# An attention block on one core: where the opening's small vector work, the residual sums and one transpose stand in the queues

## The chip, the cores and the metric

One core of one Trainium2 chip runs the whole program. The metric is the time of one execution on the device in microseconds (us). The engines are TensorE (PE; PEld is its weight load), VectorE (DVE), ScalarE (ACT), GpSimd (POOL) and SyncE (SP, which here only issues transfers). Each engine works through its own list of instructions in order and meets the others at semaphores.

## What is computed

x has the shape (4, 512, 128): four batches of 512 tokens with 128 features. Cut to what matters:

```python
xn = layernorm(x)                                   # over the 128 features
xa = ln(xn, g1, b1)
attn = window_attention(xa)    # 16 heads of 8, windows of 128 tokens: own and previous window, banded, softmax
ssm  = linear_attention(xa)    # 16 heads, phi = elu + 1.0001, causal in chunks of 128, with a running state
x1   = xn + (attn @ Wp_a + ssm @ Wo_s + biases) @ Wo + bo
blk  = x1 + gelu(ln(x1, gm, bm) @ W1 + b1m) @ W2 + b2m
ffn  = fake_fp8(xn) @ fake_fp8(weight).T + bias     # per-tensor scale from the largest absolute value
out  = x + blk + ffn
```

## The kernel before, in words

**Tiles and steps.** A batch b has N = 4 units of 128 tokens, so there are 16 units; "unit 14" is b=3, m=2. The window attention of a unit is cut into tiles by heads: two for m=0, four for each other m, NT = 14 to a batch and NTILE = 56 in all. The four lists of PE, ACT, DVE and POOL are written out over the same step counter s, from -LEAD = -7 to END = 57. In step s PE forms the transposed scores of tile s (`exp_scores`), the scores for the row maxima of tile s + 7 (`max_scores`), the output products of tile s - 2 (`window_out`), and at fixed steps the linear attention's scores and products (`lin_scores`, `lin_out`). ACT takes exponentials (`exp_tile`) and copies linear scores (`copy_lin`); POOL zeroes what lies outside the band (`mask_exp`, `mask_lin`); DVE forms row maxima (`top`), which are split into two bf16 parts, turned by PE (`turn_maxima`), copied by ACT (`maxima_copied`) and brought by SP into slots of the q stack (`load_maxima`), so that the next product subtracts them.

**Splitting.** q and k are kept as three bf16 parts (high by ACT, rest by DVE, middle and low by POOL's `split`), and SP copies them to interleaved rows of `stacks` (`stack_part`): six transfers for each of QA, KA (window) and QS, KS (linear). `max_scores(0)` waits for all twelve of QA and KA.

**Buffers.** PSUM has two-deep rings `sc`, `acc` and `misc`: the use number u of a ring waits until number u - 2 is drained.

**The opening** (before the step loop). DVE, lines 1525 to 1576: statistics and inverse root of batch 0; statistics of the others; `window_rest` of KA and QA; biases; `elu_begin`/`elu_end` of QS and KS; `head_of` (L1555), the own masks `own` (L1557, L1564) that `states` multiplies the key-value products with, `eps_col`, `mask_band` (L1570, L1571); `phi_rest`; `values(0, 0)` and `values(0, 1)` (L1426). The variances (L1359, L1361) and the inverse root (L1343 to L1348) of the tokens of batches 1 to 3 stand in steps -7 to -5, behind `top`. PE, lines 676 to 709: projections, `keep_going` (matmuls on ones, L673, whose result nobody reads), `value_biases`, `values(0, 0)`, `values(0, 1)` (L371), and then the step loop, with more `keep_going` at the steps in `KEEP_AT`. `values(0, 0)` on PE needs DVE's `elu_begin(0, KS)`; `values(0, 1)` takes the `misc` buffer that `v_bias` leaves once ACT has copied it into `b_nat` (L1198 to L1200). ACT, lines 1182 to 1202: high parts, four `zero_values` that clear the value buffers (L1052), the ELU's exponentials, the `b_nat` copies, and ten small loads (`late_rows`).

**The tail.** From the last steps on, DVE quantises: `QUANT_W_AT` = 55 the weight, `QUANT_AT` = 55, 56, 57 the tokens of b = 0, 1, 2 (`quantise`, five instructions, L1515 to L1520). PE turns the quantised weight in step 56 (L608), the quantised tokens of b=0 in step 57 (L614), and turns and multiplies the hidden layer's input (`turn_hidden_in` L622, `expand` L630, `contract` L649, `contract_last` L665). ACT's gelu stands between. In step HID_AT = 55 PE does `turn_hidden_in(0)`, `expand(0, 0)`, and then, in the loop over units, `to_columns(14)` (L535). After its last mask POOL goes through the batches: x + b_out (L1007; x has been loaded again into `skip`), then the addition of `ffn_s[b]` (L1010), which DVE's `feed_out(b)` (L1598) writes. DVE's `finish(b)` (L1608, for the last batch L1614 in two halves) adds PE's result and `skip[b]`, and SP stores it.

Of the kernel before, what the change touches and what calls it, by code (L numbers as in the profile page):

```python
# [7 lines left out]
E = 8  # L8
C = 128
G = 2  # L10
# [31 lines left out]
def attention_block_kernel(nc, x, g1, b1, Wqkv_a, bqkv_a, Wp_a, bp_a, Wqkv_s, bqkv_s, Wo_s, bo_s,  # L42
# [33 lines left out]
    KEEP_AT = {-7: 2, -6: 2, -5: 3, -4: 3, -2: 3, -1: 3, 0: 2, 1: 2}  # L76
# [12 lines left out]
    with ExitStack() as ctx:  # L89
# [232 lines left out]
        def _(pe):  # L322
# [385 lines left out]
            values(0, 1)  # L708
            pe.wait_ge(const_ready, 3)
            for s in range(-LEAD, END + 1):  # L710
                if 0 <= s < NTILE:
                    exp_scores(s)
                if s + LEAD < NTILE:
                    max_scores(s + LEAD)

# [32 lines left out]
                if s == HID_AT:  # L748
                    pe.wait_ge(w1_ready, 1)
                    turn_hidden_in(0)  # L750
                    expand(0, 0)
                for b in range(B):
                    for m in range(N):
                        if s == b * NT + NAT_AT[m]:
                            to_tokens(b * N + m)
                        if s == b * NT + OT_AT[m]:
                            to_columns(b * N + m)
                    if s == b * NT + MIX_AT:
                        mix(b)
# [139 lines left out]
        def _(pool):  # L899
# [103 lines left out]
            pool.wait_ge(b_out_set, 1)  # L1003
            for b in range(B):
                rows_b = skip[b][:, :].rearrange("p (n d) -> p n d", n=N)
                pool.wait_ge(x_reloaded, 16 * B)
                step(pool.tensor_tensor(rows_b, rows_b,  # L1007
                                        b_out[:, :].rearrange("p (a d) -> p a d", a=1).to_broadcast([P, N, P]), ALU.add))
                wait_misc_drained(pool, ("ffn", b))
# [3 lines left out]
        def _(act):  # L1013
# [172 lines left out]
            zero_values(0, 1)  # L1186
            act.wait_ge(bias_ready, 2)
            below_zero(0, QS)
            exp_min(0, QS)
            zero_values(0, 2)  # L1190
# [4 lines left out]
            zero_values(0, 3)  # L1195
# [135 lines left out]
        def _(dve):  # L1331
# [191 lines left out]


# [10 lines left out]
            for n in range(N):  # L1535
# [6 lines left out]
            stats(xn_all, N, B * N, True)  # L1542
            window_rest(0, KA)
            window_rest(0, QA)
# [6 lines left out]
            elu_end(0, QS)  # L1551
            elu_begin(0, KS)
            elu_end(0, KS)
            dve.wait_ge(ident_ready, 1)
            nc.vector.tensor_reduce(head_of[:, :], ident[:, :].rearrange("p (c h) -> p h c", h=HG), AX_X, ALU.add)\  # L1555
                .then_inc(head_ready, 1)
            step(nc.vector.memset(own[:, :, :], 0.0))  # L1557
            step(nc.vector.tensor_reduce(eps_col[:, :], ident[:, E::VP], AX_X, ALU.add))
            nc.vector.tensor_scalar(eps_col[:, :], eps_col[:, :], DEN_EPS, None, ALU.mult).then_inc(eps_set, 1)
            dve.wait_ge(head_ready, 1)  # L1560
            for s in range(G):
                half = slice(s * ROWS, (s + 1) * ROWS)
                for r in range(2):
                    nc.vector.tensor_copy(  # L1564
                        own[half, 8 * s + r:8 * s + 8:2, :],
                        head_of[half, 4 * r:4 * r + 4].rearrange("p (h a) -> p h a", a=1).to_broadcast([ROWS, 4, E + 1]))\
                        .then_inc(own_ready, 1)
# [6 lines left out]
            wait_misc_drained(dve, "v_bias")  # L1574
            values(0, 0)
# [158 lines left out]
```

## Time and profile before

| | |
|---|---|
| median of 3 runs | 250.63 us (250.4 to 252.49) |
| the profiled execution | 251.74 us, its span 250.0 us |
| granted PE clock over the span, mean | 0.986 of 2.4 GHz |
| PE busy | 218.6 us (87%) in 3237 matmul instructions |
| PE weight loads | 149.6 us (60%) |
| DVE busy | 187.1 us (75%) |
| ACT busy | 173.8 us (70%) |
| POOL busy | 155.0 us (62%) |
| HBM read, written | 3.42 MB, 1.05 MB |

The page's busy time counts a matmul's modelled pipeline, so a busy PE is not one at its peak. A row of the timeline reads: start and duration in us, the engine, the line of the kernel, the operation, what it writes and reads, the shapes, how often, and in brackets how long the engine stood idle before it and what ended that.

### The profile page before, as it was taken

The page shows a single profiled execution, that of the slowest core. Times are in us where ns is not written, and L with a number is a line of the kernel's source. Part 1 is how long each engine was busy: PE and PEld are TensorE (multiplying, and loading weights), DVE is VectorE, ACT ScalarE, POOL GpSimd, SP SyncE. Part 2 cuts the span into 40 slices and gives each one's busy share as a digit, 9 for nine tenths or more (in the row PEclk, how much of TensorE's full clock was granted, in tenths as well). Part 3 has the DMA queues.
Part 4 walks back from the last instruction along what each step waited for, and adds up shares of the span by engine and source line. Part 5 has one row for each costly group of instructions (what it writes and reads, how often), then busy time and mean ns, then how long its engine had stood idle before and what let it go on. Part 6 is the DMA issues. An engine that isn't in the chain of part 4 may idle for free. (4 is left out here: it accounts for less than half of the span.)

```text
span 250.0 us, 8422 instructions
## 1 busy us (share of the span) xinstructions
PE 218.6 (87%) x3237; PEld 149.6 (60%) x3241; DVE 187.1 (75%) x832; ACT 173.8 (70%) x301; POOL 155.0 (62%) x203
## 2 busy tenths in 40 slices
PE   4997866698979997998998889979889998999994
PEld 4854433365656754755675557657657765589764
DVE  6867998466986749599665677987776999989433
ACT  4379183878889788777587776777776899744630
POOL 8132601696889959737977775599867697021054
PEclk9999799999999999999799999999999999999999
DMA  5727471444055106202510350054000050001012
GB/s 148 199 64 205 108 204 40 117 115 125 2 159 150 41 16 183 75 4 62 151 49 16 96 142 25 4 132 129 5 4 5 4 173 3 1 0 45 0 43 86
DMA packets 26274, 19.56 MB, mean 78 GB/s; under 512 B 4469, under 2 KB 26106, under 8 KB 26234
## 3 DMA queue, kind: packets, MB, share of 16 engines
q1 hardware_dynamic: 24786, 18.88, 27.6%
q8 instruction: 26, 0.43, 0.7%
q10 hardware_dynamic: 1448, 0.14, 0.5%
q14 instruction: 14, 0.11, 0.2%
HBM read 3.42 MB, written 1.05 MB: 18 GB/s over the span
## 5 line engine op out<-in xcount | busy, mean ns | idle before, releaser
L1477 DVE CUSTOM_DVE_ANT_0 masked_s<-sc,mask_band 128x192 bf16<-128x192 f32 x192 | 56.9, 352 | 13.1 <-PE sc L434 12.8
L1113 ACT ACTIVATE pe_ring<-sc 128x1024 f32<-128x1024 f32 x56 | 57.5, 1027 | 10.0 <-PE sc L452 9.6
L965 POOL TENSOR_SCALAR_AFFINE_SELECT pe_ring<-pe_ring 128x512 f32<-128x512 f32 x48 | 30.6, 637 | 23.8 <-ACT pe_ring L1113 23.7
L1120 ACT ACTIVATE pl_ring<-sc 128x1024 f32<-128x1024 f32 x32 | 32.8, 1025 | 14.1 <-PE sc L471 14.1
L973 POOL TENSOR_SCALAR_AFFINE_SELECT pl_ring<-pl_ring 128x1024 f32<-128x1024 f32 x32 | 35.0, 1093 | 9.4 <-ACT pl_ring L1120 9.3
L492 PE MATMUL acc<-pe_ring,v 128*32 128x128 f32 x896 | 36.5, 281 | 0.0
L967 POOL TENSOR_SCALAR_AFFINE_SELECT pe_ring<-pe_ring 128x512 f32<-128x512 f32 x48 | 33.2, 693 | 0.0
L452 PE MATMUL sc<-stack 64*128 64x128 bf16 x448 | 22.3, 219 | 4.2 <-DVE maxc L1477 4.1
L492 PEld LDWEIGHTS acc<-pe_ring,v 128*32 128x32 f32 x896 | 21.3, 110 | 7.4 <-issue 0.9
L452 PEld LDWEIGHTS sc<-stack 64*128 64x128 bf16 x448 | 12.8, 94 | 18.4 <-issue 17.8
L434 PE MATMUL sc<-stack 64*64 64x192 bf16 x384 | 17.4, 257 | 5.2 <-DVE maxc L1477 4.0
L1477 DVE DVE_READ_ACCUMULATOR2_ANT maxc<- 128x1 f32 x256 | 21.2, 83 | 0.0
L507 PE MATMUL acc<-pl_ring,v 128*32 128x128 f32 x512 | 20.3, 277 | 0.0
L943 POOL TENSOR_TENSOR parts<-rest,parts 128x512 bf16<-128x512 f32 x16 | 18.6, 1164 | 1.3
L471 PE MATMUL sc<-stack 64*128 64x128 bf16 x256 | 12.7, 219 | 6.2 <-ACT pe_ring L1113 5.9
L365 PE MATMUL misc<-xT,w_cols 128*128 128x512 f32 x32 | 16.9, 620 | 0.8 <-ACT stack L1048 0.8
L941 POOL CAST parts<-rest 128x512 bf16<-128x512 f32 x16 | 10.2, 636 | 11.8 <-DVE rest L1385 9.1
L630 PE MATMUL sc<-stack,w 128*128 128x512 f32 x32 | 15.3, 604 | 0.7 <-ACT stack L1231 0.7
L471 PEld LDWEIGHTS sc<-stack 64*128 64x128 bf16 x256 | 7.2, 94 | 14.5 <-ACT pe_ring L1113 11.7
L507 PEld LDWEIGHTS acc<-pl_ring,v 128*32 128x32 f32 x512 | 15.0, 112 | 0.1
L434 PEld LDWEIGHTS sc<-stack 64*64 64x64 bf16 x384 | 7.0, 105 | 12.6 <-DVE maxc L1477 6.5
L1477 DVE CUSTOM_DVE_ANT_0 masked_s<-sc,mask_win 128x128 bf16<-128x128 f32 x64 | 14.1, 285 | 0.0
(199 smaller groups left out, 462.6 us busy)
## 6 DMA issues: line engine op xcount, KB each, us to landing
stack<-parts SPq DMA_DIRECT2D x96, 128.0 KB, 2.5
stack<-zeros SPq DMA_DIRECT2D x11, 128.0 KB, 2.9
rest<-L_attn_x SPq DMA_DIRECT2D x4, 256.0 KB, 3.9
xn_all<-L_attn_x SPq DMA_DIRECT2D x3, 256.0 KB, 4.3
out<-phi_q SPq DMA_DIRECT2D x3, 256.0 KB, 2.3
w<-L_attn_W SPq DMA_DIRECT2D x2, 256.0 KB, 3.7
xn_all<-L_attn_x SPq DMA_DIRECT2D x4, 64.0 KB, 1.9
stack<-c_cols SPq DMA_DIRECT2D x16, 16.0 KB
```

The lines of the kernel that those rows point to most:

```text
L434: ins = nc.tensor.matmul(dst[64 * z:64 * z + 64, o:o + BAND], q[s * ROWS:(s + 1) * ROWS, h, t:t + 64], k[s * ROWS:(s + 1) * ROWS, h, t - C ...
L452: ins = nc.tensor.matmul(dst[:, s * 512 + o:s * 512 + o + C], k[s * ROWS:(s + 1) * ROWS, h, key * C:(key + 1) * C], q[s * ROWS:(s + 1) * R ...
L471: ins = nc.tensor.matmul(dst[:, o:o + C], k[s * ROWS:(s + 1) * ROWS, 4 * tau + j, n * C:(n + 1) * C], q[s * ROWS:(s + 1) * ROWS, 4 * tau + ...
L492: ins = nc.tensor.matmul(a[32 * ct:32 * ct + 32, u * C:(u + 1) * C], v[b % 2][:, key, 0, o:o + 32], p[:, src:src + C], start=first_in(U, c ...
L507: ins = nc.tensor.matmul(a[32 * j:32 * j + 32, 256 + u * C:256 + (u + 1) * C], v[b % 2][:, n, 1, o:o + 32], p[:, u * 512 + j * C:u * 512 + ...
L943: pool.tensor_tensor(parts[i][:, 2, :], rest[i][:, :], parts[i][:, 1, :], ALU.subtract)\
L965: pool.affine_select(out=prev, in_=prev, pattern=[[0, 4], [-1, C]], compare_op=ALU.is_gt, fill=0.0, base=0, channel_multiplier=1)
L967: pool.affine_select(out=cur, in_=cur, pattern=[[0, 4], [1, C]], compare_op=ALU.is_ge, fill=0.0, base=0, channel_multiplier=-1).then_inc(e ...
L973: pool.affine_select(out=p, in_=p, pattern=[[0, 8], [1, C]], compare_op=ALU.is_ge, fill=0.0, base=0, channel_multiplier=-1).then_inc(lin_m ...
L1113: nc.scalar.activation(dst, src, ACT.Exp).then_inc(sc_free(use), 1)
L1120: nc.scalar.activation(pl_ring[:, lt % RL, :], sc_of(use)[:, :], ACT.Copy).then_inc(sc_free(use), 1)
L1477: ins = nc.vector.tensor_tensor_reduce(out=masked_s[:, g % 2, o:o + w], in0=sc_of(use)[:, o:o + w], in1=mask, scale=1.0, scalar=2 * NEG, o ...
```

## The change

It does the following:

- DVE: the variances and the first root round of batches 1 to 3 pass from step -7 to before `window_rest(0, KA)`; `head_of` to between the two window rests; the own masks to behind `elu_end(0, QS)`; `values(0, 0)` and `values(0, 1)` to behind `top(0)`; `states(0)` to behind the `top` of its step.
- PE: `values(0, 1)` passes to behind `max_scores(0)`; the two `keep_going` matmuls of step 0 go; in step 55 `expand(0, 0)` passes to behind `to_columns(14)`.
- ACT: each of the last two `zero_values` of the opening passes one place up.
- POOL: the four sums x + b_out are made one after another, then the four with `ffn_s`.
- DVE at the end: `feed_out(3)` passes ahead of `finish(2)`.

```diff
-    KEEP_AT = {-7: 2, -6: 2, -5: 3, -4: 3, -2: 3, -1: 3, 0: 2, 1: 2}
+    KEEP_AT = {-7: 2, -6: 2, -5: 3, -4: 3, -2: 3, -1: 3, 1: 2}
...
             values(0, 0)
-            values(0, 1)
             pe.wait_ge(const_ready, 3)
             for s in range(-LEAD, END + 1):
...
                     max_scores(s + LEAD)
+                if s == -LEAD:
+                    values(0, 1)
...
                 if s == HID_AT:
                     pe.wait_ge(w1_ready, 1)
                     turn_hidden_in(0)
-                    expand(0, 0)
                 for b in range(B):
                     for m in range(N):
                         if s == b * NT + NAT_AT[m]:
                             to_tokens(b * N + m)
                         if s == b * NT + OT_AT[m]:
                             to_columns(b * N + m)
+                if s == HID_AT:
+                    expand(0, 0)
+                for b in range(B):
                     if s == b * NT + MIX_AT:
                         mix(b)
...
             pool.wait_ge(b_out_set, 1)
+            pool.wait_ge(x_reloaded, 16 * B)
             for b in range(B):
                 rows_b = skip[b][:, :].rearrange("p (n d) -> p n d", n=N)
-                pool.wait_ge(x_reloaded, 16 * B)
                 step(pool.tensor_tensor(rows_b, rows_b,
                                         b_out[:, :].rearrange("p (a d) -> p a d", a=1).to_broadcast([P, N, P]), ALU.add))
+            for b in range(B):
                 wait_misc_drained(pool, ("ffn", b))
                 pool.tensor_tensor(skip[b][:, :], skip[b][:, :], ffn_s[b % 2][:, :], ALU.add).then_inc(skip_ready, 1)
...
             zero_values(0, 1)
+            zero_values(0, 2)
             act.wait_ge(bias_ready, 2)
             below_zero(0, QS)
             exp_min(0, QS)
-            zero_values(0, 2)
+            zero_values(0, 3)
             below_zero(0, KS)
             exp_min(0, KS)
             high_part(0, QS)
             high_part(0, KS)
-            zero_values(0, 3)
...
+            def own_heads():
+                dve.wait_ge(head_ready, 1)
+                step(nc.vector.memset(own[:, :, :], 0.0))
+                for s in range(G):
+                    half = slice(s * ROWS, (s + 1) * ROWS)
+                    for r in range(2):
+                        nc.vector.tensor_copy(
+                            own[half, 8 * s + r:8 * s + 8:2, :],
+                            head_of[half, 4 * r:4 * r + 4].rearrange("p (h a) -> p h a", a=1).to_broadcast([ROWS, 4, E + 1]))\
+                            .then_inc(own_ready, 1)
...
             stats(xn_all, N, B * N, True)
+            step(variances(slice(N, B * N)))
+            inverse_root(slice(N, B * N), 2, True, 1)
             window_rest(0, KA)
+            dve.wait_ge(ident_ready, 1)
+            nc.vector.tensor_reduce(head_of[:, :], ident[:, :].rearrange("p (c h) -> p h c", h=HG), AX_X, ALU.add)\
+                .then_inc(head_ready, 1)
             window_rest(0, QA)
...
             elu_end(0, QS)
+            own_heads()
             elu_begin(0, KS)
             elu_end(0, KS)
...
             phi_rest(0, KS)
-            wait_misc_drained(dve, "v_bias")
-            values(0, 0)
-            values(0, 1)
...
-                if s == KV_AT + 1:
-                    dve.wait_ge(own_ready, 2 * G)
-                    states(0)
...
                     top(s + LEAD)
                 if s == -LEAD:
-                    step(variances(slice(N, B * N)))
-                if -LEAD <= s < -LEAD + 3:
-                    inverse_root(slice(N, B * N), 2, s == -LEAD, 1)
+                    wait_misc_drained(dve, "v_bias")
+                    values(0, 0)
+                    values(0, 1)
+                if -LEAD < s < -LEAD + 3:
+                    inverse_root(slice(N, B * N), 2, False, 1)
...
+                if s == KV_AT + 1:
+                    dve.wait_ge(own_ready, 2 * G)
+                    states(0)
...
-            for b in range(1, B):
-                feed_out(b)
-                finish(b)
+            feed_out(1)
+            finish(1)
+            feed_out(2)
+            feed_out(3)
+            finish(2)
+            finish(3)
```

## Rows read from the trace of the kernel before

**Rows 1.** Timeline of the opening, DVE alone (columns as told above).

```profile
15.59 0.75 DVE L1385 SCALAR_TENSOR_TENSOR rest<-misc,gb,parts 128x512 f32<-128x512 f32 x1 [1.35 <-ACT parts L1069]
16.88 0.75 DVE L1385 SCALAR_TENSOR_TENSOR rest<-misc,gb,parts 128x512 f32<-128x512 f32 x1 [0.54 <-ACT parts L1069]
...
21.70 0.75 DVE L1395 TENSOR_SCALAR rest<-misc,gbs 128x512 f32<-128x512 f32 x1 [0.56 <-ACT e_min_k L1082]
...
23.09 0.38 DVE L1555 TENSOR_REDUCE head_of<-ident 128x8 f32<-128x128 f32 x1
...
23.94 0.56 DVE L1564 COPY own<-head_of 64x36 f32<-64x36 f32 x4
...
26.35 1.36 DVE L1426 TENSOR_TENSOR v<-misc,b_nat 128x512 f32<-128x512 f32 x2
27.63 0.28 DVE L1477 CUSTOM_DVE_ANT_0 masked_s<-sc,mask_win 128x128 bf16<-128x128 f32 x1
...
29.31 0.65 DVE L1359 TENSOR_SCALAR ve<-mv 128x12 f32<-128x12 f32 x1
...
31.15 0.29 DVE L1477 CUSTOM_DVE_ANT_0 masked_s<-sc,mask_win 128x128 bf16<-128x128 f32 x1
...
40.24 0.35 DVE L1477 CUSTOM_DVE_ANT_0 masked_s<-sc,mask_band 128x192 bf16<-128x192 f32 x1
```

**Rows 2.** Timeline of the opening, ACT and PE.

```profile
18.87 0.69 ACT L1082 ACTIVATE e_min_q<-misc,gbn 128x512 f32<-128x512 f32 x1 [1.23 <-PE misc L365]
...
25.85 1.13 PE L371 MATMUL misc<-w_v,xT 128*128 128x256 f32 x4 [2.15 <-ACT b_nat L1048]
...
26.91 0.57 PE L425 MATMUL sc<-stack 64*128 64x128 bf16 x8
...
41.95 0.60 PE L673 MATMUL acc<-ones 128*128 128x512 bf16 x2
```

**Rows 3.** The twelfth window-stack transfer by its line: duration ns, start, time to landing.

```profile
L830 SPq DMA_DIRECT2D stack<-parts x1: 605/605/605, 22.6 to 22.6; - x1
...
DMA to landing us min/median/max: 2.4/2.4/2.4
```

**Rows 4.** Windows: stretch, length, busy PE, PEld, DVE, ACT, POOL; granted clock; DMA.

```profile
26.90:30.50 3.60, 3.38 (x24) 1.78 (x24) 3.50 (x23) 0.00 (x0) 2.88 (x4) 0.53 0.37 76
216.00:220.00 4.00, 4.00 (x28) 3.00 (x27) 3.69 (x8) 4.00 (x10) 0.00 (x0) 1.00 0.01 2
```

**Rows 5.** Timeline of the tail, DVE and POOL.

```profile
208.39 0.80 DVE L1672 TENSOR_TENSOR dequant<-finv 128x1 f32<-128x1 f32 x1
...
210.32 1.27 POOL L1007 TENSOR_TENSOR rest<-rest,b_out 128x512 f32<-128x512 f32 x1
210.47 1.21 DVE L1518 TENSOR_SCALAR xT<-xT 128x128 f32<-128x128 f32 x1
...
211.71 0.29 DVE L1519 TENSOR_TENSOR k_nat<-k_nat,xT 128x128 f32<-128x128 f32 x1
...
214.53 0.69 DVE L1520 TENSOR_TENSOR stack<-k_nat,xT 128x512 bf16<-128x512 f32 x1
...
223.47 1.38 DVE L1516 TENSOR_SCALAR xT<-k_nat 128x512 int32<-128x512 int32 x1
```

**Rows 6.** Timeline of the tail, PE.

```profile
211.40 0.38 PE L535 MATMUL misc<-ident,nat 128*128 128x128 f32 x2
...
212.72 0.23 PE L608 MATMUL misc<-ident,wq 128*128 128x128 bf16 x1
...
215.84 0.40 PE L614 MATMUL misc<-ident,stack 128*128 128x128 bf16 x4
```

**Rows 7.** Timeline of the end: PE's last matmuls, POOL's last sum, DVE's last sums.

```profile
243.99 2.94 PE L665 MATMUL acc<-w,stack 128*128 128x128 f32 x24 [0.25 <-ACT stack L1240]
245.40 1.27 POOL L1010 TENSOR_TENSOR rest<-rest,e_min_k 128x512 f32<-128x512 f32 x1 [0.35 <-DVE e_min_k L1598]
246.75 0.76 DVE L1614 TENSOR_TENSOR phi_q<-acc,rest 128x256 f32<-128x256 f32 x2 [1.50 <-POOL rest L1010]
```

More of the change, by code:

```diff
@@ L1551, in _ @@
             elu_end(0, QS)
+            own_heads()
             elu_begin(0, KS)
             elu_end(0, KS)
[L1554 to L1557, printed above, removed]
             step(nc.vector.tensor_reduce(eps_col[:, :], ident[:, E::VP], AX_X, ALU.add))
             nc.vector.tensor_scalar(eps_col[:, :], eps_col[:, :], DEN_EPS, None, ALU.mult).then_inc(eps_set, 1)
[L1560 to L1567, printed above, removed]
             dve.wait_ge(const_ready, 3)
```

## The prediction

> **What bounds the kernel now.** I read the views in this order: the page's busy shares and its 40 slices, the timeline of the opening, the timeline of the last 50 us, and last the windows for the granted clock. The shares (PE 87%, DVE 75%, ACT 70%, POOL 62%) name no single bound, so the two ends, where the change sits, have to be read by themselves. Three things are to be seen.
>
> First, in the opening the vector engine (DVE) sets the pace. From the first maxima at 27.63 to the start of the seventh tile of maxima at 40.24 it works almost without a gap [rows 1], and TensorE (PE) waits for it. Ahead of that DVE has holes: 1.35 us before the first window rest (15.59), 0.54 before the second (16.88), 0.56 before the second ELU begin (21.70) [rows 1]. The first maxima are late for a different reason: PE's queue holds values(0,1) ahead of max_scores(0), and that product waited 2.15 us for ScalarE's (ACT's) bias copies, so the scores began only at 26.91 [rows 2]. Their operands had landed earlier: the last of the twelve window-stack transfers was issued at 22.6 and took 2.4 [rows 3], which is 25.0.
>
> Second, in the tail PE is full: 4.00 of 4.00 us busy in 216 to 220 [rows 4], and the five windows of the same length behind it, up to 240, show the same 4.00. Whatever delays PE at 215 therefore ends the kernel later by as much, and so does nothing else that is small.
>
> Third, the very end: PE's last 24 matmuls run from 243.99 to 246.93, while the first half of the last sum on DVE starts at 246.75, after POOL's last skip sum (245.40 to 246.67) [rows 7].
>
> **The opening, step by step.** The variances and the first root round stand behind the first maxima from 29.31 to 31.13, 1.82 us [rows 1]; they go to the hole of 1.35 before the first window rest. Without the slow first instruction (0.65; POOL was working then, and has nothing to do ahead of 15.59) they take about 0.2 us an instruction, 1.35 for seven. They fit; cost 0 to 0.1, and what they might delay (KA's middle part) is not wanted by SyncE's (SP's) queue until its first six transfers of some 0.6 each [rows 3] are issued. The head reduction, 0.38, goes into the hole of 0.54: free. The own masks, a memset and four copies (0.56 for the copies, some 0.8 in all [rows 1]), go into the hole of 0.56: the key side's ELU is 0.25 later, which I carry.
>
> DVE's queue up to top(0) then loses 0.38 + 0.8 (masks), 1.36 (both values, which now follow top(0)) and gains 0.25: it is ready at 27.63 - 0.38 - 0.8 - 1.36 + 0.25 = 25.35, or 25.6 with the small gaps between. The scores can't start before 25.0 [rows 3]; from their start at 26.91 to top(0) at 27.63 it was 0.72 [rows 1, 2]. So top(0) starts at about 25.7: **1.9 us sooner**. Cover: if ACT's or SP's queue were later, it would be the stacks, not DVE, that are late next.
>
> ACT: one zero fill of 0.9 goes into the 1.23 that ACT waited before 18.87 [rows 2], the others move up one place; the bias copies lose a fill of 0.9 ahead of them and gain the 0.25 of the ELU, so they end about 0.6 sooner, so PE gets values(0,1) right after the first scores, and ACT's ten small loads, which stand behind those copies, are issued 0.6 sooner too. No queue gets an added transfer. PE: values(0,1) (1.1 us) now stands behind max_scores(0) and ahead of max_scores(1); the second scores aren't wanted until top(0) and the values are through (25.7, the 1.68 from 27.63 to 29.31, and 1.36: 28.7), so it costs nothing.
>
> From top(0) on DVE does the same as before, less 1.82, plus 1.36 of values: top(6) comes 1.9 + 1.82 - 1.36 = **2.36 us sooner** than 40.24. states(0) passes from before top(5) to before top(6); the first exponentials gain by it, top(6) doesn't. Then PE turns the maxima and ran two keep-going matmuls for 0.60 at 41.95, ahead of the first linear scores [rows 2], for which ACT was waiting; without them I take **0.5**. The body starts 2.36 + 0.5 = 2.86 sooner. It is all event-driven, so I let the whole 2.86 pass through it. Bounds: from 1.0 (if c_cols, behind ACT's loads, or the stacks take over) to 3.4 (top(0) right at the landing, all of 0.60).
>
> **Unit 14's columns.** to_columns(14) waits for DVE's nat(14), long done, and in its new place runs while expand(0,0) would wait for ACT's copy anyway. That takes its 0.3 to 0.4 us [rows 6] off PE's path, if nothing later takes it back.
>
> **Skip sums at once.** This is the edit that can cost. Before, POOL did one sum with b_out at 210.32 (1.27 us) [rows 5] and then waited for the feed-forward result. Now four stand in a row, about 210.3 to 215.6. Beside them DVE quantises. What the trace shows is a lockstep: L1672, one element per partition, took 0.80 beside a POOL mask; L1518 on 128 elements took 1.21 and ended at 211.68, just after the first sum (211.59); L1516 on 512 elements took 1.38 beside a skip sum, where its sisters take 0.43 [rows 5]. Each POOL operation holds up one DVE operation by about 0.95 to 1.0 us, then lets it in. L1519 would start at 211.71 [rows 5], some 0.1 after the first sum's end, which is when the second starts. Three further sums thus hold DVE three times: +3.0 us. The quantised tokens of b=0 were ready at 214.53 + 0.69 = 215.22 [rows 5]; now 218.2. PE turns them in order: at 215.84 before [rows 6], now at about 218.25, **+2.4 us**. Ahead of that the turn of the quantised weight (212.72 [rows 6]) waits too, some 2 us, but that is part of the same 2.4. It also swallows the 0.3 of unit 14's columns. Behind the waiting turns stand expand(0,1), expand(1,0), to_tokens(15) and all of the contractions, on a full PE: nothing gives it back. Bounds: 0 (DVE always wins the place between two sums) to 3 x 1.27 = 3.8 of delay, or 3.2 on PE.
>
> The Trainium skill (SBUF — State Buffer, "Who interferes with whom") says that a vector instruction with two SBUF inputs or in a two-port mode and a GpSimd instruction share a port pair, that the first to issue has it for its whole instruction, and the other blocks fully. By the letter of that three sums would cost 3.8 and PE 3.2; the 0.95 of [rows 5] is less, since the DVE instruction was issued some 0.3 us into POOL's, so the sum keeps the rows' price.
>
> **The end.** With the sums out of the way POOL's last piece follows the last feed result directly, and feed_out(3) stands ahead of finish(2). The last half on DVE then waits for PE (246.93) alone instead of standing behind a first half that began at 246.75: 247.51 becomes about 247.3, **-0.2**. The other sums of this stretch were not on PE's path.
>
> **Sum.** -2.86 + 2.4 - 0.2 = -0.66. The profiled execution took 251.74 (span 250.0); it would be 251.1. It is 1.1 over the median of the three runs, so against the median: 250.63 - 0.66 = 250.0.
>
> **Rivals.** (a) *The sums don't hold DVE*: it gets in between them, or the four run beside work that needs none of it. For it: POOL waits on its own semaphore between two sums, which leaves a small gap, and L1519's start, 0.1 after the first sum's end, may fall into it. Against: all three kinds that come next on DVE (shared scale, bit mask, two-input sum) show held examples in [rows 5], and only one of the five operations can win any one gap. Then -2.86 - 0.3 - 0.2 = -3.36: 247.3.
> (b) *The wait cools PE, and the kernel is slower.* The 2.15 us wait at 23.7 [rows 2] was followed by a stretch at 0.53 of the clock [rows 4]: 3.6 us with (1 - 0.53) x 2 x 3.6 = 3.4 us of it at 1.2 GHz. In the opening that cost little, DVE being the bound. The new wait for the quantised weight, about 2 us at 212.5, is as long, and behind it PE is full: 3.4 us at half speed cost up to 1.7. 250.0 + 1.7 = 251.7, slower by 1.0. It decides if the fall comes behind 214 and the wait for the tokens doesn't cover it; against it, the wait is broken by other matmuls sooner than in the opening.
> (c) *The opening gains 1.0 only*, since ACT's copy of the first maxima stands behind its ten loads: 250.63 - 1.0 + 2.2 = 251.8.
> (d) The columns edit does nothing: with (a), 247.6.
>
> **Chances.** The forecast 0.42 (by itself 249.0 to 251.0), (a) with (d) 0.28, (b) 0.14, (c) 0.12, the rest 0.04. A change under 1% (2.5 us) is about what a measurement of this kernel can't tell from none. Faster by over 1% (below 248.1) is nearly all of (a) and a little of the forecast: 0.28. Slower by over 1% (above 253.1) needs (b) or (c) together with a dearer tail: 0.07. Range: 247.0 to 252.2.
>
> **What would show it.** Right: maxima from about 25.7, top(6) from about 37.9 instead of 40.24, and the first linear scores 2.9 sooner than right behind the keep-going pair of 41.95; four POOL sums in a row with L1519, L1520 and L1515 at over 1 us each beside them; an idle PE ahead of the turned weight and the turned tokens; the last contraction ending about 0.5 sooner than 246.93. Wrong: L1519 and L1520 at their 0.29 beside the sums (then (a)); a granted clock of 0.5 behind 214 (then (b)); PE waiting for the first maxima's columns instead of for DVE (then (c)); or a body whose stages don't keep the 2.9 us.

## The result, and the profile after

The changed kernel took **253.39 us** (median, 251.36 to 255.68) against 250.63 for the kernel before it; with 15 runs of each the ratio is 1.0097, with a 95% interval of 1.0071 to 1.0122. The change makes the kernel slower by 1%. Medians here and below are over all runs, while ratios leave out the runs over 1.5% above the fastest of their kernel: five of twelve in e10, at most three in any other of the kernels tried. I had said 250.0 and a range up to 252.2: the prediction was wrong, in size and in sign.

The profiled execution of the changed kernel took 253.39 us, with a span of 251.6; that of the kernel before took 251.74, with a span of 250.0. First the page of the changed kernel, its shares and its 40 slices:

```profile
PE 222.2 (88%) x3235; PEld 150.9 (60%) x3239; DVE 187.7 (75%) x832; ACT 174.1 (69%) x301; POOL 155.0 (62%) x203
...
PEclk9997996899999997998899999999999999799999
```

The shares are those of before. The PEclk line is not: before it dips in two places, here in five. The windows show how low the clock is in each of them (mean over the window; the last line is the body, from the third tile's exponentials to the last one's):

```profile
22.00:25.50 3.50, 3.47 (x14) 2.34 (x15) 3.30 (x14) 1.80 (x13) 1.43 (x2) 0.51 0.59 153
39.10:46.00 6.90, 6.36 (x59) 2.84 (x62) 2.12 (x13) 5.22 (x8) 3.28 (x3) 0.51 0.32 90
97.00:100.60 3.60, 3.60 (x18) 2.33 (x14) 0.73 (x3) 1.80 (x3) 2.45 (x4) 0.53 0.45 118
117.50:121.10 3.60, 3.43 (x51) 2.39 (x52) 2.61 (x12) 2.08 (x4) 3.60 (x5) 0.53 0.55 147
213.10:216.70 3.60, 3.60 (x9) 1.97 (x9) 3.46 (x5) 0.87 (x2) 1.12 (x1) 0.53 0.00 0
45.20:206.20 161.00, 145.98 (x2704) 100.16 (x2704) 121.13 (x578) 124.64 (x200) 123.25 (x158) 0.98 0.27 73
```

All five lie at the lower of TensorE's two levels, 1.2 GHz, some 20.5 us together; the execution before had 6.8, at 27.0 [rows 4] and at 119.2. Now the opening on DVE, whose rows answer to [rows 1]:

```profile
13.92 0.18 DVE L1348 TENSOR_SCALAR rs<-rt 128x24 int32<-128x24 int32 x1
...
14.79 0.75 DVE L1389 SCALAR_TENSOR_TENSOR rest<-misc,gb,parts 128x512 f32<-128x512 f32 x1
15.46 0.37 DVE L1562 TENSOR_REDUCE head_of<-ident 128x8 f32<-128x128 f32 x1
...
20.32 0.18 DVE L1530 MEMSET own<- 128x144 f32 x1
20.53 0.57 DVE L1534 COPY own<-head_of 64x36 f32<-64x36 f32 x4
...
24.65 0.29 DVE L1481 CUSTOM_DVE_ANT_0 masked_s<-sc,mask_win 128x128 bf16<-128x128 f32 x1
...
26.34 1.28 DVE L1430 TENSOR_TENSOR v<-misc,b_nat 128x512 f32<-128x512 f32 x2
27.55 0.28 DVE L1481 CUSTOM_DVE_ANT_0 masked_s<-sc,mask_win 128x128 bf16<-128x128 f32 x1
```

The moved instructions stand in their new places, and the first maxima start 2.98 us sooner than at 27.63 [rows 1]. The root round, though, didn't find the hole of 1.35 us that it was meant for: it is done at 14.75 and the first window rest follows at 14.79, without an idle time (more on this below). PE now has the first scores ahead of the second values, and no keep-going pair ahead of the first linear scores (L471), at 38.33:

```profile
24.00 0.61 PE L425 MATMUL sc<-stack 64*128 64x128 bf16 x8
24.54 1.57 PE L371 MATMUL misc<-w_v,xT 128*128 128x256 f32 x4
...
38.33 0.40 PE L471 MATMUL sc<-stack 64*128 64x128 bf16 x8
```

The tail answers to [rows 5, 6]. PE, DVE and POOL, from 208.9:

```profile
208.91 5.31 POOL L1010 TENSOR_TENSOR rest<-rest,b_out 128x512 f32<-128x512 f32 x4
209.06 1.21 DVE L1522 TENSOR_SCALAR xT<-xT 128x128 f32<-128x128 f32 x1
...
210.30 1.38 DVE L1523 TENSOR_TENSOR k_nat<-k_nat,xT 128x128 f32<-128x128 f32 x1
...
211.71 1.31 DVE L1524 TENSOR_TENSOR wq<-k_nat,xT 128x128 bf16<-128x128 f32 x1
213.06 1.45 DVE L1519 TENSOR_SCALAR k_nat<-xn_all,fscale 128x512 f32<-128x512 f32 x1
213.08 0.23 PE L608 MATMUL misc<-ident,wq 128*128 128x128 bf16 x1 [1.92 <-DVE wq L1524]
...
214.05 3.15 PE L630 MATMUL sc<-stack,w 128*128 128x512 f32 x4
...
216.19 0.69 DVE L1524 TENSOR_TENSOR stack<-k_nat,xT 128x512 bf16<-128x512 f32 x1
...
217.71 0.40 PE L614 MATMUL misc<-ident,stack 128*128 128x128 bf16 x4
```

Four POOL sums in 5.31 us, and beside each of them one DVE instruction of 1.2 to 1.45 us. PE waits 1.92 us for the quantised weight, and what it does next runs at half clock: the four matmuls of expand(0,1) take 3.15 us. At the end, which answers to [rows 7]:

```profile
245.85 2.94 PE L665 MATMUL acc<-w,stack 128*128 128x128 f32 x24 [0.25 <-ACT stack L1244]
247.22 0.42 DVE L1620 TENSOR_TENSOR phi_q<-acc,rest 128x256 f32<-128x256 f32 x1 [0.90 <-PE acc L665]
...
248.84 0.43 DVE L1620 TENSOR_TENSOR phi_q<-acc,rest 128x256 f32<-128x256 f32 x1 [1.20 <-PE acc L665]
```

**Where the time went.** The distance from a profile's start to the first window rest differs between executions of the same code (last section), so the opening is measured behind the start, in two ways. "Projection" is where PE's first projection (L365) starts, counted from the span's start; no edit reaches what stands ahead of it. "To tile 2" goes from there to the exponentials of tile 2 on ACT. "Opening" is from the first window rest on DVE to the exponentials of tile 2 on ACT, "body" from there to those of tile 55; "weight turned", "tokens turned" and "last half" are counted from tile 55's exponentials to L608, to the first L614 and to the last half sum on DVE. The last column counts the stretches at half clock that lie inside the body.

```
profile            projection  to tile 2  opening  body    weight turned  tokens turned  last half  stretches in body
before             13.62       34.49      32.52    159.50  5.11           8.23           39.48      1
changed            11.69       33.56      30.45    160.96  6.87          11.51           42.63      2
changed, again     13.80       32.00      30.07    162.08  6.87          11.51           42.64      3
e1_sums_back       11.73       33.40      29.62    160.70  4.90           8.23           39.35      2
e2_sums_only       11.58       34.72      32.50    159.36  6.88          10.74           41.86      1
e3_keep_back       13.82       31.79      29.86    162.14  6.88          11.53           42.66      3
e4_sums_keep_back  13.73       33.90      31.08    159.43  4.89           8.23           39.36      1
e5_open_only       11.54       33.30      29.67    161.03  5.11           8.23           39.46      2
e6_end_only        13.82       36.52      33.71    159.35  4.89           8.23           39.35      1
e7_two_sums        11.38       32.90      29.70    160.89  5.85           8.80           39.93      2
e8_filler          12.12       34.18      31.08    159.26  4.89           8.23           39.35      1
e9_gated           14.28       31.83      29.80    159.02  4.89           8.23           39.36      1
e10_gated_filler   11.61       33.01      29.46    157.86  4.90           8.23           39.36      0
e12_no_keep_only   11.90       34.43      32.43    159.41  5.11           8.23           39.47      1
```

For the changed kernel against the one before: opening -2.07, body +1.46, tail +3.15. The first window rest 0.80 sooner and a last piece shorter by 0.19 make the rest of the +1.55 of the two spans. Counted from the projection the opening is only 0.93 shorter.

**The hole that isn't always there.** "Opening" leaves out what stands between the projection and the first window rest, and there the new opening pays. PE turns x (L693) in 1.06 us in one group of profiles (before, changed again, e3, e4, e6, e9) and in 0.60 to 0.94 in the other, and the projection starts at 13.6 to 14.3 or at 11.4 to 12.1. With a late projection DVE is idle ahead of the first window rest, as in [rows 1]. With an early one it isn't: in e2, the old opening, the rest follows right behind the statistics. First the line of before, then PE and DVE of e2:

```profile
11.75 1.06 PE L693 MATMUL misc<-ident,x_all 128*128 128x128 f32 x4
```

```profile
10.21 0.60 PE L693 MATMUL misc<-ident,x_all 128*128 128x128 f32 x4
...
12.87 0.90 DVE L1371 BATCH_NORM_AGGREGATE mv<-st_all 128x2 f32<-128x6 f32 x12
13.80 0.75 DVE L1386 SCALAR_TENSOR_TENSOR rest<-misc,gb,parts 128x512 f32<-128x512 f32 x1
```

There the root round delays it: from the projection to the rest it is 2.0 to 2.2 us with the old opening (e2, e12) and 3.1 to 3.8 with the new one (changed, e1, e5, e7, e8, e10). So "to tile 2" the new opening with the keep-going pair is 2.7 shorter where the projection is late (e3, e9 against before), and 1.4 to 1.8 where it is early (e5, e7, e10 against e2).

In e6 and e12 the first maxima came 0.9 later after the first window rest than before, with the same code ahead of them. A fall of the clock (at 26.7 and 22.7) lies over values(0, 1) there, which PE has ahead of the first scores; in e6 (before: 1.13 us):

```profile
26.89 2.07 PE L371 MATMUL misc<-w_v,xT 128*128 128x256 f32 x4 [2.15 <-ACT b_nat L1050]
```

It hides the pair's 0.54 in e12's opening. Before and e2 have their fall just behind that product, at 27.0 and 25.5.

### The profile page after: what moved, and what is told of

It is laid out like the page before. It is cut to its first block, busy times and chain, and to the rows that moved or that the text cites. A ratio compares the mean times of both kernels' runs of the same rounds, so it can differ in the third digit from the quotient of the medians.

```text
span 251.6 us, 8414 instructions
## 1 busy us (share of the span) xinstructions
PE 222.2 (88%) x3235; PEld 150.9 (60%) x3239; DVE 187.7 (75%) x832; ACT 174.1 (69%) x301; POOL 155.0 (62%) x203
## 4 chain that ended last, share of the span: by engine, by line
PE 49%; DVE 26%; ACT 15%; issue 7%; ACTq 1%; DMA 1%; DVEq 0%
DVE masked_s L1481 8%; ACT pe_ring L1117 6%; PE sc L630 5%; PE acc L492 5%; PE acc L649 4%; PE sc L471 4%; PE misc L365 4%; PE sc L452 3%; PE acc L507 3%; PE acc L519 2%; PE sc L434 2%; PE misc L528 2%; DVE rest L1399 2%; PE sc L682 2%; PE misc L535 2%
## 5 line engine op out<-in xcount | busy, mean ns | idle before, releaser
L452 PE MATMUL sc<-stack 64*128 64x128 bf16 x448 | 22.9, 223 | 3.7 <-DVE maxc L1481 3.5
L365 PE MATMUL misc<-xT,w_cols 128*128 128x512 f32 x32 | 18.8, 683 | 0.8 <-DVE rest L1389 0.5
L471 PE MATMUL sc<-stack 64*128 64x128 bf16 x256 | 12.9, 221 | 5.5 <-ACT pe_ring L1117 5.0
L630 PE MATMUL sc<-stack,w 128*128 128x512 f32 x32 | 16.5, 647 | 0.5 <-ACT stack L1235 0.5
L471 PEld LDWEIGHTS sc<-stack 64*128 64x128 bf16 x256 | 7.3, 95 | 13.7 <-ACT pe_ring L1117 11.3
```

Source lines behind the costliest of these rows:

```text
L452: ins = nc.tensor.matmul(dst[:, s * 512 + o:s * 512 + o + C], k[s * ROWS:(s + 1) * ROWS, h, key * C:(key + 1) * C], q[s * ROWS:(s + 1) * R ...
L471: ins = nc.tensor.matmul(dst[:, o:o + C], k[s * ROWS:(s + 1) * ROWS, 4 * tau + j, n * C:(n + 1) * C], q[s * ROWS:(s + 1) * ROWS, 4 * tau + ...
L630: ins = nc.tensor.matmul(dst[:, j * 512:(j + 1) * 512], w1[:, k * P:(k + 1) * P], hT[b % 2], start=True, stop=True)
```

## The experiments

Every kernel computes the whole reference. Ratios are to the kernel before, run beside it, with their 95% intervals; medians in us.

**Four to split the change.** The theory was that the sums at once cost the time; the rival, that the removed keep-going pair does. e1 puts the old loop of POOL back into the changed kernel:

```diff
             pool.wait_ge(b_out_set, 1)
-            pool.wait_ge(x_reloaded, 16 * B)
             for b in range(B):
                 rows_b = skip[b][:, :].rearrange("p (n d) -> p n d", n=N)
+                pool.wait_ge(x_reloaded, 16 * B)
                 step(pool.tensor_tensor(rows_b, rows_b,
...
-            for b in range(B):
                 wait_misc_drained(pool, ("ffn", b))
```

> The changed kernel with POOL's sums in their old order. Lockstep theory (three more sums hold DVE three times, PE waits 1.9 us for the quantised weight and then falls to 1.2 GHz): the tail gets back 2.0 of wait and 1.3 of half clock, so 3.3 less than the changed kernel's 253.4, about 250.1, and L1523, L1524 take 0.29 on the weight. Rival, the clock in the opening and the body took it all and the tail would be late anyway: under 1 us less, 252.5 or more.

Measured: 249.97, ratio 0.9939 (0.9904 to 0.9974). With its sums at once the kernel is 1% slower than before, without them 0.6% faster: this edit is worth about 4 us here. The tail's rows account for 3.3 of it (42.63 against 39.35); the time at half clock is lower too (table below).

e2 is the kernel before with only that edit (the diff of e1, the other way round).

> The kernel before with only the four sums made at once. Lockstep theory: +2.4 by the wait for the turned tokens alone, up to +3.3 if the granted clock falls behind the wait: 253.0 to 253.9. Rival (the sums hurt only together with the shifted opening): within 0.5 of 250.6.

Measured: 254.11, ratio 1.0098 (1.0065 to 1.0132): 2.5 us dearer by itself. Two PE rows of its tail:

```profile
212.54 0.23 PE L608 MATMUL misc<-ident,wq 128*128 128x128 bf16 x1 [1.69 <-DVE wq L1521]
...
216.41 0.40 PE L614 MATMUL misc<-ident,stack 128*128 128x128 bf16 x4 [0.84 <-DVE stack L1521]
```

No fall of the clock here; the tokens are turned 10.74 - 8.23 = 2.51 later, and PE waited for them a second time. The median lies 0.2 over the 253.9 that I had allowed; the ratio gives the 2.4 expected without a fall.

e3 is the changed kernel with the keep-going pair back:

```diff
-    KEEP_AT = {-7: 2, -6: 2, -5: 3, -4: 3, -2: 3, -1: 3, 1: 2}
+    KEEP_AT = {-7: 2, -6: 2, -5: 3, -4: 3, -2: 3, -1: 3, 0: 2, 1: 2}
```

> The changed kernel with the two keep-going matmuls of step 0 back. Theory that their loss let the granted clock fall at 39.1 (6.8 us at 1.2 GHz, 1.4 lost between tiles 0 and 2): the fall goes, 1.4 less, and the matmuls cost 0.5, so 0.9 less than the changed kernel. Rival, the fall comes with PE's idle time while DVE forms maxima, whatever these two do: fall stays, 0.5 more or the same.

Measured: 252.67, ratio 1.0064 (1.0030 to 1.0098), 0.3% under the changed kernel, with intervals that overlap. The fall at 39.1 is gone from this profile, as the theory had it; but e4, e5 and e7 have the pair too, and a fall at 40.3, 39.0 and 38.4. So the pair doesn't keep it away. e4 has both edits undone, the sums and the pair.

> The changed kernel with both back: POOL's old order and the two keep-going matmuls. If the two effects add: 3.3 + 0.9 = 4.2 less than the changed kernel, 249.2, and with no more stretches at half clock than the kernel before. If the keep-going matmuls don't hold the clock: as e1 or 0.5 over it.

Measured: 249.30, ratio 0.9917 (0.9879 to 0.9954). The two kernels with the sums at once are at 1.006 and 1.010, the two without at 0.992 and 0.994; within each pair the intervals overlap.

**The opening alone, the end alone, and a dose.** e5 is e4 with the old place of expand(0, 0) and the old order of the last feeds, so only the opening is new:

```diff
                 if s == HID_AT:
                     pe.wait_ge(w1_ready, 1)
                     turn_hidden_in(0)
+                    expand(0, 0)
...
-            feed_out(1)
-            finish(1)
-            feed_out(2)
-            feed_out(3)
-            finish(2)
-            finish(3)
+            for b in range(1, B):
+                feed_out(b)
+                finish(b)
```

> The opening's edits alone, with the two keep-going matmuls of step 0 kept; POOL's sums, unit 14's columns and the order of the last sums as before. If the opening is worth what its rows say (top(6) 2.36 us sooner, carried through the body): ratio 0.9906, 2.4 less than the kernel before. Rival, that the gain of the opening is only 1 us or so: ratio 0.996. e4 had 0.9917 with the two edits of the end on top, so 0.9917 to 0.994 is the middle.

Measured: 249.20, ratio 0.9930 (0.9892 to 0.9968). e6 is the kernel before with those two edits alone (the same diff, the other way round).

> Unit 14's columns ahead of the expansion and feed_out(3) ahead of finish(2), nothing else. By the sum of the prediction 0.3 us less through PE's path and nothing by the order of the sums: ratio 0.999, not to be told from 1. Rival, the columns make the kernel slower (they stand ahead of a product that ACT waits for): 1.001 or more.

Measured: 249.82, ratio 0.9965 (0.9928 to 1.0002), not told apart from nothing. Its tail says why unit 14's columns gain nothing (ACT and PE):

```profile
214.56 0.36 ACT L1140 ACTIVATE oT<-misc 128x256 f32<-128x256 f32 x1
214.59 0.23 PE L608 MATMUL misc<-ident,wq 128*128 128x128 bf16 x1
...
215.07 0.63 PE L622 MATMUL misc<-ident,stack 128*128 128x128 f32 x4 [0.26 <-ACT oT L1140]
```

The weight is turned 0.22 sooner (4.89 against 5.11), and then the next turn waits for ACT's copy of the columns, which is late behind its table load. The tokens are turned at 8.23, as before.

e7 has one more sum behind the first (on e4), a dose between one and four:

```diff
             for b in range(B):
-                rows_b = skip[b][:, :].rearrange("p (n d) -> p n d", n=N)
                 pool.wait_ge(x_reloaded, 16 * B)
-                step(pool.tensor_tensor(rows_b, rows_b,
+                for a in ((0, 1), (), (2,), (3,))[b]:
+                    rows_a = skip[a][:, :].rearrange("p (n d) -> p n d", n=N)
+                    step(pool.tensor_tensor(rows_a, rows_a,
...
```

> e4 with the second of POOL's sums directly behind the first, the others in their old places: one sum beside the quantisation instead of three. Lockstep theory: L1523 on the weight takes 1.38, L1524 its 0.29 again; DVE is 1.1 late, PE had 0.4 to 0.6 of slack there, so the turned tokens are 0.5 later against tile 55, and the end too: 0.5 over e4, with no fall of the clock behind it. Rival, the sums cost by their number less than proportionally (the first extra one takes most): 1.5 or more over e4.

Measured: 249.35, ratio 0.9917 (0.9875 to 0.9959). POOL, DVE and PE in its tail:

```profile
207.87 2.62 POOL L1012 TENSOR_TENSOR rest<-rest,b_out 128x512 f32<-128x512 f32 x2
...
209.25 1.38 DVE L1524 TENSOR_TENSOR k_nat<-k_nat,xT 128x128 f32<-128x128 f32 x1
...
210.67 0.29 DVE L1525 TENSOR_TENSOR wq<-k_nat,xT 128x128 bf16<-128x128 f32 x1
...
211.02 0.23 PE L608 MATMUL misc<-ident,wq 128*128 128x128 bf16 x1 [0.89 <-DVE wq L1525]
```

One sum more, one DVE instruction more at 1.38; the next is at its own 0.29, and the tokens are turned 0.57 later. So on DVE the delay goes by the count of the sums that stand beside the quantising, about 1.0 us each; PE has some 0.5 us of slack first and sees 0.57 of one sum and 2.51 of three. In the time of all runs the 0.5 doesn't show: the ratio is e4's.

**The clock.** e8 (on e4) puts matmuls without use into two places where PE would wait:

```diff
             values(0, 0)
+            keep_going(4)
...
                     exp_scores(s)
+                if s == 0:
+                    keep_going(5)
```

> e4 with nine more keep-going matmuls, in PE's idle time only: four behind values(0,0), five between the first exponentials' scores and the next maxima's. Clock theory (the time at 1.2 GHz in and behind the opening comes from PE's idle time there): mean time at half clock below e4's 11.0 us, by 2 to 4, and the time 0.5 to 1.5 less. Rival, the stretches fall where they like: the same mean, and the same time or 0.3 more.

Measured: 249.29, ratio 0.9955 (0.9914 to 0.9997). The time at half clock is 4 us lower than e4's, as expected, but no time is gained. In its profile the filler isn't only in idle time: the four matmuls behind values(0, 0) fall under a stretch at half clock, take 1.91 us, and the first maxima come 1.3 us later after the first window rest than in e4 (11.25 against 10.00). e9 (on e4) keeps the sums together but holds them back until DVE has quantised:

```diff
+            pool.wait_ge(xq_ready, 3)
+            sum_b(0)
+            sum_b(1)
             for b in range(B):
+                if b == 1:
+                    pool.wait_ge(xq_ready, 4)
+                    sum_b(2)
+                    sum_b(3)
                 wait_misc_drained(pool, ("ffn", b))
```

> e4, but POOL makes its sums of b=0 and 1 only when the tokens of b=2 are quantised, and those of b=2 and 3 when b=3 is. None stands beside the first four quantisations then, not even the one that did in the kernel before. Lockstep theory: L1523 and L1522 on the weight take 0.3 or less, the weight is ready 1.0 sooner, PE doesn't wait for it anyway: the last half sum starts 39.3 behind tile 55, as in e4, the ratio is e4's 0.992. Rival, the sums delay something at their new place (feed_out or finish): 0.5 or more over e4.

Measured: 248.93, ratio 0.9918 (0.9886 to 0.9950). The sums go to 217.86, behind the last DVE piece (POOL), and the piece that took 1.21 and 1.38 beside them takes its own time (DVE):

```profile
207.97 0.23 DVE L1531 TENSOR_SCALAR xT<-xT 128x128 f32<-128x128 f32 x1
208.24 0.29 DVE L1532 TENSOR_TENSOR k_nat<-k_nat,xT 128x128 f32<-128x128 f32 x1
...
217.86 2.62 POOL L1011 TENSOR_TENSOR rest<-rest,b_out 128x512 f32<-128x512 f32 x2 [10.00 <-DVE stack L1533]
```

e10 has the edits of e8 and e9 together.

> e9 with the nine keep-going matmuls of e8. If filling PE's idle time keeps the clock up: mean time at half clock 7 us or less as in e8 (e4 11.0), ratio 0.990 to 0.993. If the filler costs what it saves: e9 or 0.3 over it.

Measured: 249.28, ratio 0.9912 (0.9872 to 0.9951). The medians are less far apart: 249.28 is 0.9954 of the 250.42 beside it. Its profiled execution had no fall of the clock at all (window of its body):

```profile
44.60:202.50 157.90, 142.35 (x2696) 98.08 (x2698) 121.20 (x578) 124.54 (x201) 123.20 (x159) 1.00 0.28 75
```

**Twice more.** e11 is the changed kernel again, beside e9 and e10.

> The changed kernel once more, on the same chip as e9 and e10, for what varies from run to run: ratio 1.007 to 1.012 and a mean time at half clock of 15 to 20 us; the tail from tile 55 to the last half sum 41.9 us where the clock holds and 42.7 where it falls behind the wait for the quantised weight (before 39.5).

Measured: 254.20, ratio 1.0134 (1.0092 to 1.0175), a little over what I expected; its tail is 42.64. e12 is the kernel before without the pair, the diff of e3 the other way round.

> The kernel before without the two keep-going matmuls of step 0, nothing else. By the sum of the prediction: 0.5 less, ratio 0.998. Clock theory (e1 against e4 and the changed kernel against e3 had 3.3 and 4.4 us more at half clock without them, and a stretch of 3.4 us costs the body 1.4): mean time at half clock 3 us over the kernel before's 9 to 10, and 0.5 - 1.3 = 0.8 more time, ratio 1.002 to 1.005. Rival, only the new opening is touched by it: no more time at half clock.

Measured: 249.92, ratio 0.9980 (0.9946 to 1.0014), with 8.8 us at half clock: the clock theory, which wanted 3 us more of it and a slower kernel, missed, and the rival came.

The mean time at half clock is a number that every run gives, not only the profiled one: 2 x (1 - mean granted clock) x span. By kernel, mean over its runs:

```
kernel                      runs  us at half clock  median us
before (in four groups)     35    8.8 to 10.6       250.42 to 251.65
changed                     15    18.0              253.39
changed, again               6    18.2              254.20
e1 (no sums, no pair)       12    14.3              249.97
e2 (sums alone)             12     8.7              254.11
e3 (changed, pair back)     12    13.6              252.67
e4 (no sums, pair)          12    11.0              249.30
e6 (the end alone)          12     8.9              249.82
e7 (e4, one sum more)       12     8.2              249.35
e8, e10 (with filler)       12     7.0, 7.1         249.29, 249.28
e9 (gated sums)             11     9.8              248.93
e12 (before, no pair)       12     8.8              249.92
```

In the first row 35 is the largest of the four groups. e5 isn't in the table: one of its runs took 271.84 us with a long time at half clock, and the other eleven are at 9.4. One run of the kernel before, beside e5 to e8, took 1047.48 us and counts nowhere.

## Why the prediction was wrong, step by step

**The opening: mechanism right, one step wrong.** The prediction said 1.9 us sooner for the first maxima, 2.36 for the seventh tile, and 0.5 for the pair, 2.86 in all. Behind the first window rest it was even better: the seventh tile comes 2.7 to 3.1 us sooner (21.61 to 22.00 after the rest in e3, e5, e7, e9 and e10, against 24.66). The pair shows by itself: from the seventh tile's maxima to the first linear scores on ACT it is 2.15 without it (changed, e1, e12) and 2.69 with it (before), 0.54 against my 0.5. Rival (c), ACT's copy as the next thing late, is out: the first exponentials start 2.9 to 3.7 us sooner too, counted from the first window rest (2.1 in e8, with its filler). The step that missed stands ahead of that: "They fit; cost 0 to 0.1". The root round fits only where the projection is late. I had read the hole of 1.35 in one profile, and that was a late one; in the early ones there is no hole, and the round's seven instructions (13.43 to 14.75 in the changed kernel) cost about 1 us. In the changed kernel's own profile a fall at 39.1 takes another 1.3 back: from the exponentials of tile 1 to those of tile 2 it is 4.69 us there and 3.39 in the others, but for the changed kernel's second profile (4.19, with a fall at 41.1).

**The step that failed: "It is all event-driven, so I let the whole 2.86 pass through it."** It doesn't pass through whole. The body takes 157.86 us without a stretch at half clock, 159.0 to 159.5 with one, 160.7 to 161.0 with two, 162.1 with three: about 1.4 us for each stretch, of 3.4 us. The profiles with the old opening (before, e2, e6, e12) have one each; the ten with the new one have 17 together, 1.7 each, so by them about 1.0 us goes there. That the new opening brings them isn't shown: with the pair and the old sums its whole time at half clock is no longer (8.2 to 11.0 us in e4, e5, e7 and e9, against 8.8 to 10.6), and part of the old opening's lies in the opening (27.0 before, 25.5 in e2), where DVE sets the pace. Over runs the new opening is worth 0.6 to 0.8% (e1, e4, e5), 1.5 to 2.1 us, where 2.86 would be 1.1%; the root round and the body's stretches both stand in that difference. I had a fall of the clock only as a rival, and only at one place, although the profile before showed two (27.0 and 119.2), the second in the middle of the body. What decides where a fall comes is open: e8 has a lower mean time at half clock than e4 (7.0 against 11.0), but neither its time nor that of e10 is told apart from e4 and e9. I had also taken the keep-going pair as pure cost. In the new opening the kernels without it have more half clock (14.3 and 18.0 us against 11.0 and 13.6 with it), in the old opening not (8.8 against 10.0, and a time of 0.998); so it isn't the pair by itself, and what it is worth is within the intervals.

**The tail: mechanism right, price 2.4 too small by a fall of the clock.** I said that three sums more hold DVE three times, +3.0, so that the tokens are ready at 218.2, and PE turns them 2.4 later. Measured from tile 55's exponentials, the tokens are ready 3.07 later, and PE turns them 2.51 later in e2, whose clock stayed up: the sum by itself was right within 0.1. On DVE it is the three held pieces, 1.38, 1.31 and 1.45 us instead of 0.29, 0.29 and 0.49. In the changed kernel the tokens are turned 11.51 - 8.23 = 3.28 later. The 0.77 between is rival (b), by its rows: behind the wait of 1.92 us stands the half clock of 213.1 to 216.7. I had given it 0.14 and a price of 1.7; it came in all three profiles that have both the new opening and the sums at once, and cost 0.77, because it first fills PE's second wait (0.84 in e2), which then is gone. The Trainium skill (SBUF — State Buffer, "Who interferes with whom") has the first of the two keep the shared ports for its whole instruction and the other blocked. The trace agrees: four sums take 5.31 us, and each of the four DVE pieces beside them ends 0.05 to 0.3 us behind the end of a sum. That the delay is less than the 3.8 of three sums follows from the pieces' own work: the three more that are held take 4.14 us in all, and 1.07 of it they would have taken anyway. Rival (a), sums that don't hold DVE, is out by the rows, and by e7's dose.

**Unit 14's columns: the step "takes its 0.3 to 0.4 us [rows 6] off PE's path, if nothing later takes it back" met its if.** ACT's copy takes it back (e6); I carried nothing of it in the sum, as the delay by the sums would swallow it.

**The end: right.** I said -0.2; from 39.48 to 39.35 in e6 it is -0.13, and it doesn't show in the time.

**The sum.** For the changed kernel's profile against the one before, counted from the projection: opening -0.9, body +1.5, tail +3.15, last piece -0.2, together +3.5. Of this the falls of the clock are 1.3 (at 39.1), 1.5 (one stretch more in the body) and 0.8 (in the tail), 3.5 in all. Without them it would be about 0, where I had said -0.66; that is the root round's 1 us, less what the rest of the opening gained beyond my sum. That this profile's span is only 1.55 longer is luck of the start: its projection came 1.93 sooner. The result over the runs is 253.39 - 250.63 = +2.8, with the interval of the ratio at +1.8 to +3.1. The clock shows there too: the changed kernel has 18.0 us at half clock against 8.8 to 10.6, and at the body's 1.4 for 3.4 us that is +3.0 to +3.8, an estimate from the two tables. Why the changed kernel has so much more of it stays open: e3 (13.6) and e1 (14.3) say that both the sums and the missing pair go with it, e2 (8.7) and e12 (8.8) that neither does it alone in the old opening. Beside the missed clock, the weights were wrong: two terms of about the same size and opposite signs stood on each other, and I took the saving at full value.

**A version that beats both.** The opening is worth keeping, the sums at once are not. e4, e7 and e9 are at 0.992 of the kernel before, with intervals wholly below 1, and 1.8% under the changed kernel; they aren't told apart from one another, nor from e1, e5, e8 and e10. Of the first three e4 is the smallest edit. The root round back in its old place, with the rest of the new opening kept, is the version that the rows suggest next; it wasn't tried.

## What to carry to other kernels

Work moved "out of the way" onto an idle engine is not idle work for its neighbours: before POOL instructions are put together, look at what DVE does in these microseconds, and multiply one held row by their count; a gate that put them a few microseconds later cost nothing here. A hole read in one profile may be missing in the next execution: look for it in several before work is moved into it, and count from an event that the edit can't reach. With a clock that falls in stretches, read the mean granted clock of every run and not of one profile, and don't carry a saving of 2 us through a long body at full size unmeasured. When a gain and a loss of the same size stand against one another, measure both edits alone first.

## What the runs showed of the hardware that I had not expected

**The same code starts at different distances.** From the span's start to the first window rest it is 13.80 to 16.64 us over the profiles, with 15.59 before and 13.80 in e2, whose opening is the same code. About 2 us of it arise where PE turns x: in six profiles PE's matmuls there take 1.06 us, in seven 0.60 and in e1 0.94 (rows above), and the projection is 2 us later in the six. The granted clock in the windows reads 1.00 there in both groups, so the mean granted clock doesn't count it. It also seems to be in the times: the runs of the kernel before with 6.9 to 8.0 us at half clock took either 249.2 to 250.1 us or 251.3 to 252.1, and none between. The profile before (251.74) is a late one, and e2's, an early one, is e2's fastest run. Why PE is slower there in some executions stays open.

**A memset holds DVE too.** Rows of DVE beside POOL's two memsets of the state, first before, then e6, then the changed kernel:

```profile
5.71 1.58 DVE L1344 TENSOR_SCALAR rs<-rt 128x8 int32<-128x8 int32 x1
5.85 1.41 POOL L929 MEMSET state<- 128x768 f32 x2
```

```profile
5.62 1.65 DVE L1361 TENSOR_SCALAR ve<-mv 128x4 f32<-128x4 f32 x1
```

```profile
5.92 1.45 POOL L932 MEMSET state<- 128x768 f32 x2
6.03 0.67 DVE L1348 TENSOR_SCALAR rs<-rt 128x8 int32<-128x8 int32 x1
```

An instruction of eight elements takes 1.58 us and ends with the second memset, or 0.67 where it starts behind the first one's begin and ends with that one; a like one of 24 elements takes 0.18 alone (13.92 in the changed kernel). So by these rows a POOL instruction that only writes holds a DVE instruction with one input as well. That the clock's falls come at another place because of the shifted start is a guess that no run here tells from chance.

**Half clock costs less than half.** A stretch of 3.4 us at 1.2 GHz costs the body 1.4 us by the table, not 1.7. That the slower matmuls fill some of PE's waits is the plausible reason, and wasn't tried by itself.
